# A third rotation buffer, an earlier first rotation, and two of four low halves on Pool in a slot-attention, attention and expert kernel

### What does this kernel compute?

```python
# 1. slot attention over the context, 3 passes
Pn = rmsnorm(P, input_norm_w); k_proj = Pn @ Wk.T; v_proj = Pn @ Wv.T
for _ in range(3):
    q = rmsnorm(slots, slot_norm_w) @ Wq.T
    attn = softmax(q @ k_proj.T * scale, axis=slots)
    attn = attn / (attn.sum(axis=context) + EPS)
    slots = gru_cell(attn @ v_proj, slots, ...)
# 2. causal self-attention, 16 heads of 32
q, k, v = split(x @ w_qkv.T)
q = rmsnorm(rope(q), q_norm_w); k = rmsnorm(rope(k), k_norm_w)
out = softmax(causal(q @ k.T / sqrt(32))) @ v @ w_out.T
# 3. two of six experts
out = sum_e weight_e * (gelu(x @ w1[e]) @ w2[e])
x = x + (each part of layernorm(x) or x in turn)
```

### Which lines change?

Three parts. In the query stages of the second and third pass and the update stages of the first and second pass, Pool takes the low halves of chunks 0 and 2 with a semaphore of its own; VectorE keeps chunks 1 and 3. The spreading product of the query stage stands behind the closing matmuls of one unit instead of two. In the rotary stage a third rotation buffer is used, the rotation of tile 0 stands ahead of the last normalization and waits for the squares, ScalarE squares tile 0 ahead of its copy of row tile 2, and a small Sqrt activation stands at the stage's beginning.

```diff
+        ROT = (rope_t[:, 0], rope_t[:, 1], pair32[0])
+        def pool_has(stage, c):
+            return c % 2 == 0 and 0 < stage < 2 * ITERS - 1
+        def wait_low(eng, stage, c):
+            if pool_has(stage, c):
+                eng.wait_ge(pool_low, low_count(stage, c))
+            else:
+                eng.wait_ge(move_low, low_count(stage, c))
...
+                def pool_lows(stage):
+                    for c in range(C):
+                        if pool_has(stage, c):
+                            pool.wait_ge(move_high, C * stage + c + 1)
+                            pool.tensor_tensor(qu[:, 1, c], ea[:, c], qu[:, 0, c], ALU.subtract).then_inc(pool_low, 1)
+                if not first:
+                    pool_lows(2 * it)
...
+                pool_lows(2 * it + 1)
...
-                        act.wait_ge(move_low, 2 * C * (it + 1))
+                        wait_low(act, 2 * it + 1, C - 2)
+                        wait_low(act, 2 * it + 1, C - 1)
...
-            for i in range(TT - 1):
+            act.activation(st[:, 46:47], ones[:, 0:1], ACT.Sqrt)
+            for i in range(TT - 2):
                 high_x(0, i)
...
             head_squares(0)
+            high_x(0, TT - 2)
             high_x(0, TT - 1)
...
                 def query_low(f):
+                    if pool_has(2 * it, f):
+                        return
...
                 def update_low(c):
+                    if pool_has(2 * it + 1, c):
+                        return
...
-            tile_norm(x1, xn, 5, xn_set, TT - 1)
-            low_x(0, TT - 2)
...
-                rot = rope_t[:, n % 2]
-                if n >= 2:
-                    dve.wait_ge(qk3_low, n - 1)
+                rot = ROT[n % 3]
+                dve.wait_ge(rope_sq, n + 1)
+                if n >= 3:
+                    dve.wait_ge(qk3_low, n - 2)
...
+            rotate(0)
+            tile_norm(x1, xn, 5, xn_set, TT - 1)
+            low_x(0, TT - 2)
             for n in range(2 * TT):
                 head_norm(n)
-                rotate(n)
                 if n == 0:
                     low_x(0, TT - 1)
+                else:
+                    rotate(n)
...
                 dve.wait_ge(head_rms, n + 1)
+                if n >= 2:
+                    dve.wait_ge(qk_set, n - 1)
...
-                        if f == 2:
+                        if f == 1:
                             broadcast(0)
...
-                    pe.wait_ge(move_low, 2 * C * it + c + 1)
+                    wait_low(pe, 2 * it, c)
...
-                    pe.wait_ge(move_low, 2 * C * it + C + c + 1)
+                    wait_low(pe, 2 * it + 1, c)
```

More of the change, by code:

```diff
@@ L291, in slot_kernel @@
         mask_set = sem("mask_set")
+        pool_low = sem("pool_low")
         pair_kept, sums_inverted, far_set = sem("pair_kept"), sem("sums_inverted"), sem("far_set")
@@ L338, in slot_kernel, with low_count @@
         block = stack.enter_context(nc.Block())
+        def pool_has(stage, c):
+            return c % 2 == 0 and 0 < stage < 2 * ITERS - 1
+        def low_count(stage, c):
+            mine = pool_has(stage, c)
+            return sum(pool_has(s, k) == mine for s in range(stage) for k in range(C)) + \
+                sum(pool_has(stage, k) == mine for k in range(c + 1))
+        def wait_low(eng, stage, c):
[3 more added lines that the diff above has]
+                eng.wait_ge(move_low, low_count(stage, c))
         def iterations(eng, body):
@@ L635, in head_scale @@
                 pool.wait_ge(head_r, n + 1)
-                rot = rope_t[:, n % 2].rearrange("p (h d) -> p h d", h=H)
+                rot = ROT[n % 3].rearrange("p (h d) -> p h d", h=H)
                 pool.tensor_tensor(rot, rot, rope_t[:, 5, o + 32:o + 32 + H].unsqueeze(2).to_broadcast([P, H, HD]), ALU.mult)\
@@ L643, in head_low @@
                 at = 1 if n < TT else 2
-                pool.tensor_tensor(qk3[n % 2][:, :, at], rope_t[:, n % 2].rearrange("p (h d) -> p h d", h=H),
+                pool.tensor_tensor(qk3[n % 2][:, :, at], ROT[n % 3].rearrange("p (h d) -> p h d", h=H),
                                    qk3[n % 2][:, :, 0], ALU.subtract).then_inc(qk3_low, 1)
@@ L932, in head_high @@
                     act.wait_ge(qk_turned, n - 1)
-                src = rope_t[:, n % 2].rearrange("p (h d) -> p h d", h=H).unsqueeze(2).to_broadcast([P, H, 2, HD])
+                src = ROT[n % 3].rearrange("p (h d) -> p h d", h=H).unsqueeze(2).to_broadcast([P, H, 2, HD])
                 to = qk3[n % 2][:, :, 0:3:2] if n < TT else qk3[n % 2][:, :, 0:2]
@@ L981, in att_halves @@
                 act.activation(att_t[:, g, :, 0], att32[g % 2].rearrange("p (i t) -> p i t", i=TT), ACT.Copy).then_inc(att_high, 1)
-            act.activation(st[:, 46:47], ones[:, 0:1], ACT.Exp)
+            act.activation(st[:, 47:48], ones[:, 0:1], ACT.Exp)
             keep_m(0)
```

### Where does the old version spend its time?

One profiled execution on the slowest core, in us unless ns is written; L12 is line 12 of the kernel. 1 busy time (PEld: TensorE's weight loads), 2 busy tenths in 40 slices (PEclk: granted clock), 3 DMA queues, 4 the chain that ended last, 5 costly groups with the idle time before them and its releaser, 6 DMA issues.

```text
span 1495.2 us, 23469 instructions
## 1 busy us (share of the span) xinstructions
PE 1468.1 (98%) x7237; PEld 681.3 (46%) x7237; DVE 873.7 (58%) x1837; ACT 591.7 (40%) x1120; POOL 140.9 (9%) x285
## 2 busy tenths in 40 slices
PE   8999999999999999999999999999999999999999
PEld 4444444444444444444444443444444444445563
DVE  4577777777544545555555435666665555476743
ACT  5565444544322444443332223444443232157431
POOL 1111111111000000000000000000000002072400
PEclk9999999999999999999999999999999999999999
DMA  9256666666434233231112322333332122100000
GB/s 353 57 149 154 170 189 183 183 184 157 121 85 113 85 102 108 98 98 56 56 49 71 85 92 80 103 98 100 104 91 77 49 78 78 43 1 6 17 1 29
DMA packets 146824, 147.78 MB, mean 99 GB/s; under 512 B 84363, under 2 KB 84619, under 8 KB 146773
## 3 DMA queue, kind: packets, MB, share of 16 engines
q1 hardware_dynamic: 146500, 146.08, 34.1%
q0 software_dynamic: 272, 1.05, 0.2%
HBM read 105.11 MB, written 25.21 MB: 87 GB/s over the span
## 4 chain that ended last, share of the span: by engine, by line
PE 88%; DVE 5%; ACT 3%; issue 1%; POOL 1%; DMA 1%; SPq 0%; DVEq 0%; POOLq 0%; ACTq 0%
PE banks L1608 87%; DMA pn<-in_x 1%; PE banks L1864 0%; POOL ea L644 0%; ACT qu L701 0%; DVE ea L1327 0%; PE banks L1611 0%; ACT pt L710 0%; DVE hs L1039 0%; DVE qu L1324 0%; DVE ea L1201 0%; ACT pn L701 0%; DVE rb L1179 0%; PE banks L1898 0%; DVE qu L1197 0%
## 5 line engine op out<-in xcount | busy, mean ns | idle before, releaser
L1608 PE MATMUL banks<-qu,pt 128*128 128x512 f16 x2304 | 530.4, 380 | 4.6 <-DVE qu L1197 3.4
L1608 PE MATMUL banks<-ah,pn 128*128 128x512 f16 x2304 | 528.8, 379 | 2.9 <-DVE ah L1247 2.5
L1608 PEld LDWEIGHTS banks<-qu,pt 128*128 128x128 f16 x2304 | 225.3, 98 | 279.1 <-DVE ea L1201 4.3
L1608 PEld LDWEIGHTS banks<-ah,pn 128*128 (+1 forms) x2304 | 223.2, 98 | 281.0 <-issue 16.1
L790 ACT ACTIVATE ea<-banks,st 128x512 f32<-128x512 f32 x192 | 149.2, 777 | 496.8 <-DVE st L1237 496.8
L1247 DVE SCALAR_TENSOR_TENSOR ah<-ea,st,ah 128x512 f16<-128x512 f32 x192 | 144.2, 751 | 151.6 <-ACT ah L795 151.6
L1235 DVE TENSOR_REDUCE st<-banks 128x1 f32<-128x512 f32 x192 | 132.5, 690 | 124.4 <-PE banks L1608 124.4
L1608 PE MATMUL banks<-pn 128*128 128x512 f16 (+4 forms) x760 | 174.9, 384 | 1.3 <-DMA pn<-in_wk 1.0
L795 ACT ACTIVATE ah<-ea,st 128x512 f16<-128x512 f32 x192 | 138.5, 722 | 82.1 <-DVE st L1245 81.9
L1250 DVE SCALAR_TENSOR_TENSOR acc<-ea,st,acc 128x512 f32<-128x512 f32 x192 | 143.1, 745 | 0.0
L1608 PE MATMUL banks<-hs,wr 128*128 128x512 f16 x576 | 129.0, 379 | 0.2
(11 more groups left out here) (258 smaller groups left out, 1031.9 us busy)
## 6 DMA issues: line engine op xcount, KB each, us to landing
pt<-pt_scratch SPq DMA_DIRECT2D x128, 256.0 KB, 2.7
wr<-weight_units SPq DMA_DIRECT2D x80, 256.0 KB, 2.7
cx<-in_ctx SPq DMA_DIRECT2D x64, 256.0 KB, 3.0
pt_scratch<-pt SPq DMA_DIRECT2D x64, 256.0 KB, 3.0
weight_units<-wr SPq DMA_DIRECT2D x28, 256.0 KB, 3.0
cx<-in_wqkv_t SPq DMA_DIRECT2D x24, 256.0 KB, 2.8
cx<-in_w_t SPq DMA_DIRECT2D x24, 256.0 KB, 2.7
cx<-in_w SPq DMA_DIRECT2D x24, 256.0 KB, 2.7
```

What stands on the lines that cost most here:

```text
L1608: return pe.matmul(o, w, r, start=start, stop=stop, **kw)
```

### How long did it take before?

| what | before |
|---|---|
| time, median of 3 | 1496.55 us |
| the profiled execution: its time, its span | 1497.12 us, 1495.2 us |
| TensorE (PE) busy | 1468.1 us, 98% |
| VectorE (DVE) busy | 873.7 us, 58% |
| ScalarE (ACT) busy | 591.7 us, 40% |
| Pool busy | 140.9 us, 9% |
| chain that ended last | PE 88%, DVE 5%, ACT 3% |

### What was expected?

TensorE was taken to bound the kernel, idle only at seams between stages; 2.4 + 0.5 + 0.8 + 2.1 = 5.8 us of 1496.55. As Pool beside VectorE may take some, likeliest 1491.2 us, range 1488.8 to 1494.0.

### Did it help?

Run time stayed within half a per cent, down by 0.34%.

The changed kernel takes 1491.53 us (median of 7 runs, 1490.98 to 1492.40) against 1496.83 us in the 7 runs of before beside it; the ratio is 0.9966, 95% interval 0.9957 to 0.9976, which is 3.6 to 6.4 us less. The forecast was 1491.2 us, 1488.8 to 1494.0.

A forecast was written before the change was run, and what follows sets the result against it.

The forecast's parts named there:

- The query seams: Second and third pass: two subtractions on Pool and the earlier spreading product ready the last low half 1.2 us sooner, 2.4 in all.
- The clock in the second query seam: Second pass's query seam: granted clock stood at 0.50; with fewer gaps it may stay up, counted at 0.5 us.
- The update seams: First and second pass: TensorE's products wait only some tenths for the last low halves; 0.4 us each, 0.8 in all.
- The rotary stage: Earlier table load and head 0 rotation, about 1 us of TensorE's 2.13 wait; third buffer about 1.1; together 2.1 us.
- The third buffer: Rotary stage: removes the 0.19 us wait at nearly every later turn, about 1.1 us over the stage.
- The feared way to slower: Query seams and rotary stage: clock falls, about 1.1 us each, and delayed turning, about 1500 us; slower by over 0.2%: 0.03.

### Why the prediction came out right in the total and wrong in its shares

The kernel became 5.3 us faster (1496.83 to 1491.53, 3.6 to 6.4 by the interval) because TensorE, busy 98% of the span, stands still less at the seams between stages. A query seam runs from the sum of the slots' squares to the first maximum of the scores, an update seam from the spreading product to the first gate's tanh, and the rotary stage from the last turn of the slots to the first score product of the attention. The main cause is the rotary stage: with its part of the change alone the kernel took 1493.67 us against 1495.92, and the stage 44.4 instead of 47.2 us. The second is the spreading product, three matmuls earlier: alone it took 0.64 us off each of two query seams. Pool's low halves are nearly worthless: alone they left the time at 1495.97 against 1495.92. By the stages the three parts, each tried alone, add up: 2.82 (rotary stage) + 1.28 (spreading product) + 0.56 (Pool, 0.14 in each of four seams) = 4.66 us. The changed kernel shows 2.80 in the rotary stage, 1.56 in the query seams and 0.28 in the update seams, 4.64 us together, where the second pass's query seam is compared at full clock (12.19 us).

- **The query seams, predicted 1.2 us per pass: the step that failed.** It gave 0.6 to 0.7 us to each of VectorE's operations also while Pool subtracts, and 1.15 us to each of Pool's. Each of these subtractions reads two operands in SBUF, and side by side VectorE's took 1.15 us and Pool's pair 2.72 (1.16 and 1.53). With Pool's subtractions left out VectorE's was back at 0.69 and the seam 0.46 us shorter, 10.95 instead of 11.41. (TensorE then does not wait for those halves either, but the seam's end hangs on VectorE's last one.) That is 1.24 us less than the 12.19 of before, so the 1.2 us counted are the seam without this slowing. Measured with it: 0.78 us per pass, 0.64 of it by the earlier product, just as counted, and 0.14 by Pool where some 0.55 was left to it. The Trainium skill says on the page "SBUF — State Buffer", section "Who interferes with whom", that a VectorE instruction with two SBUF inputs contends with a GpSimd (Pool) instruction that reads SBUF. The traces agree: 1.15 against 0.69 us.
- **The clock in the second query seam, predicted 0.5 us: not shown to be the change's.** The granted clock was 0.50 there in the profiled execution before, and the seam took 13.19 instead of 12.19 us. But two kernels with that seam unchanged, the one with the rotary part alone and the one with the third buffer alone, took 12.19 us with the clock at 1.00. The fall came elsewhere in other executions, at the head of the rotary stage. So 1.0 us of the 5.1 us between the two traces is owed to where one execution's clock fell. The time of 5.3 us less is above the 4.6 of the stages, which lie within its interval. The time of the kernel before varies by itself: of its 49 runs beside the experiments 27 took 1494.6 to 1496.1 us and 22 took 1496.4 to 1497.3, while six of the seven beside the changed kernel took 1496.5 or more. Against the 1495.92 us of 33 of these runs the changed kernel is 4.4 us faster, but the two were not measured side by side. Whether the change makes the falls of the clock rarer stays open.
- **The update seams, predicted 0.8 us together: mis-sized**, 0.14 each, 0.28 together. The slower subtraction took back most of what they could gain: without Pool's subtractions the seam was 7.65 instead of 8.01 us, 0.50 less than the 8.15 of before.
- **The rotary stage, predicted 2.1 us: right in both mechanisms, too small in size.** The wait at the first turn fell from 2.13 to 0.75 us, 1.4 us where 1.0 was counted. The load of the Sqrt table moved beside the last gate, and the first root came 11.7 instead of 13.1 us behind the last slots' turn. In both traces ScalarE's copy of the last row tile starts 11.2 us behind that turn, and before the change only the load of 1.28 us stands between it and the root, so nearly all by which the root moved is the load's. What the early rotation adds to the earlier turn was not tried. The page "ScalarE: Activation LUTs" of the Trainium skill gives such a load 1283 ns, in section "What ACT_TABLE_LOAD costs", and the trace has 1.28 us. The third buffer was counted at 1.1 us from the 0.19 us of idle time shown at nearly every later turn. Alone it was worth 1.43 us, and taken out of the changed kernel 1.83, with the turns at 3.9 instead of 3.5 to 3.7 us from start to start. The displayed idle time undersold it, since the ends of pipelined matmuls are modelled: before, two turns without a wait between them started 3.49 us apart and those with the displayed 0.19 us 3.85 us apart, a difference of 0.36. The 12 matmuls between two turns are shown as 2.75 us long, though without a wait the next turn starts 2.59 us after them, so 0.16 us of each wait is hidden.
- **The buffer and the early start need one another in part.** With the early start but two buffers the first turn came 1.4 us earlier, and from the first to the last it then took 26.94 us instead of 26.52, so that the stage kept only 0.97 us of it. The third buffer alone gave 1.43 us, and both together 2.80: 0.40 us comes only with both.
- **The feared way to slower did not come.** TensorE's first wait in the query seam became 1.56 instead of 1.69 us, and the rotation put ahead of the last normalization delayed no turn: the block of 24 matmuls behind it started 11.02 us after the last slots' turn, 11.01 before.

That the total was met is in part luck, since errors went both ways. The query and update seams were counted at 3.2 us and measured 1.84, the rotary stage at 2.1 against 2.8, and the clock at 0.5 from one execution's fall. The terms give 5.8 us, and the likeliest time took 0.45 off for Pool running beside VectorE. The slowing by Pool cost more, 0.46 in each query seam and 0.36 in each update seam, 1.64 us in all, and it was left out of the terms where it belonged.

### What carries over to other kernels?

In this kernel moving half of a chain of two-input operations from VectorE to Pool has to be priced with both slowed while they run side by side, from 0.69 to 1.15 us for VectorE's. For another kernel look for the same pair already overlapping in the trace, or count that much as a first estimate. A buffer's worth is read from the start-to-start distance of the repeating operation with and without the wait, not from the idle time shown before it. Where a matrix engine is nearly always busy, moving one product ahead by a few matmuls at a seam, on a chain that everything behind it waits for, can gain those matmuls in full: here three matmuls and 0.64 us.

### What did the runs show of the hardware that was not expected?

Pool's and VectorE's subtractions with two inputs in SBUF slow one another: 0.69 to 1.15 us on VectorE, and 2.72 us for a pair on Pool whose like takes 1.15 to 1.16 us alone in the rotary stage. VectorE's product that reads one operand from PSUM ran unchanged at 0.68 us beside Pool's second subtraction in the query seam. The granted clock falls to 0.50 in some executions and not in others of the same stretch: 13.19 us against 12.19 in the second query seam, and 46.84 against 44.42 in the rotary stage.
